# Attention and gated network on one core: a new order of the same operations on all five queues

## The chip, the core and the metric

One core of a Trainium2 chip runs the whole program in one launch. Its engines are TensorE (PE), VectorE (DVE), ScalarE (ACT), GpSimd (POOL) and SyncE (SP), which here only issues DMAs. The metric is the device time of the launch in microseconds; every comparison below uses the same inputs and the same host layout of the weights.

## The reference, cut to what matters

The input x has 8 sequences of 512 tokens and 256 features. Everything is float32.

```python
# per sequence; 16 heads of 64, all 64 features of a head are rotated
h   = layernorm(x) * ln_scale + ln_bias
c_q, c_kv = h @ w_down_q.T, h @ w_down_kv.T          # 128 wide each
q, k, v   = rope(c_q @ w_up_q.T), rope(c_kv @ w_up_k.T), c_kv @ w_up_v.T
a   = softmax(q @ k.T / 8) @ v                       # per head
x1  = layernorm(x + (a @ w_out.T + x))
f   = silu(x1 @ w1 * s1) * (x1 @ w2 * s2)            # 1024 wide
f   = gelu(f @ h1 * sh1); f = gelu(f @ h2 * sh2)
out = layernorm(x1 + f @ w3 * s3)
```

## The kernel before, in words

The program has two stages. The first runs attention over the 8 sequences and leaves x1 in DRAM; the second runs the network over the 8 sequences. The change touches the first stage alone. Most products take their operands as a high and a low part (a rounded copy and what it leaves), so that one f32 product becomes two or three faster ones.

**One head.** For head h PE does four groups of work that repeat 16 times in a sequence: the scores of the *next* head in two halves (`scores`, L612: 4 matmuls of 128x512 each into two banks of `ps_s`), four `transposes` (L632: four 128x128 blocks of the exponentials into one of two `ps_t` banks), and four `values` (L644: two matmuls into `ps_v`). ACT makes the exponentials (`exps`, L734, two halves), copies each transposed block as a high part (`pt_his`, L741) and copies the finished `ps_v` of the head before into `ua` and `ub` (`copy_pv`, L749). DVE takes the negated maxima (`maxes`, L867, two halves) and the low parts of the transposed blocks (`pt_los`, L873). The waits form a chain: maxima wait for scores, exponentials for maxima, transposes of a head for all four exponentials of it, `pt_hi` for the transposes, `pt_lo` for `pt_hi`, values for `pt_lo`; the third and fourth `pt_hi` wait for the first and second values, the third transposes for the first `pt_lo`, and the first values of a head for `copy_pv` of the head before. I call the four steps of a head 0 to 3.

**Pieces in between.** All other work of a sequence is cut into pieces that are set between these steps: `qk` (a rotary projection, w=0 for q and 1 for k, e the even or odd half, g the group of four heads), `v` (a tile of values), `hT` and `c` (turning the normed input, projecting it down), `rb` (turning the reciprocal sums of a pair of heads), `out` (a quarter of half of the output projection). Each such piece is a product into the one bank `ps_m`; `misc` of PE (L550) waits, before it issues a piece, until ACT or DVE has emptied `ps_m` of the piece before. DVE has more pieces: `ln` 1 and 2 (the two layernorms in six pieces of four operations each; layernorm is L159), `rinv` (reciprocals of the sums, and a copy of them spread out), `look` (OR of all network weights, in three chunks per sequence, from which a flag at the end picks the form of the network's products). ACT has `hi` as well (below).

**What sets the order.** Three tables, `PE_PLACES` (L72), `ACT_PLACES` (L90) and `DVE_PLACES` (L108), say for each head and each place between its steps which pieces stand there. In each engine's `body` (L687, L823, L999) a head is a fixed list of steps with `place(h, i)` calls between them. Each engine runs its list strictly in order. `keys` (L358) maps a piece to this, the next or the previous sequence; in the last sequence `IN_LAST` (L132) puts the turning of the network's first input (`x`) and the flag's product at the places of `v` pieces. POOL's `body` (L1087) and SP's `body` (L502) are written out line by line.

**The ring of `hl`.** A group of four heads of q or k is one unit; there are 8 per sequence. POOL multiplies the projections with cosines and sines (`multiply`, L377) and combines them (L388); ACT makes the high part in `hl` (`rope_his`, L757, the piece `hi`); POOL the low part (`rope_los`, L399); SP moves the unit from `hl` to `q_st` or `k_st` with 16 DMAs (`moves`, L422). There is one `hl`, so the next `hi` waits until those DMAs have landed. POOL also adds `ua` and `ub` for each pair of heads (`add_parts`, L1069), for which DVE's part of `rb` waits. The scores of a group wait for its `moves`.

**SP's other work.** Copies of the network weights to DRAM (`copy_w`), the input of the next sequence (`load_xn`), the input again for the residual (`load_xr`, which DVE's `out` pieces of half 0 need), the store of x1 (`store_x1`, which waits for the last piece of `ln` 2 of the sequence before), the chunks for the looks (`load_look`), and in the last sequence the network's first inputs (`load_network`) and weights (`load_weights`). SP's queue is in order too.

Of the kernel before, what the change touches and what calls it, by code (L numbers as in the profile page):

```python
# [61 lines left out]
def nth(b, key):  # L62
# [10 lines left out]
    {3: [('qk', 0, 0, 2)], 6: [('rb', 7)], 8: [('out', 1, 0)], 9: [('qk', 0, 1, 2)]},  # L73
    {2: [('v', 0, 1)], 6: [('qk', 1, 0, 2)], 9: [('qk', 1, 1, 2)]},
    {5: [('out', 1, 1)], 8: [('out', 1, 2)]},
# [6 lines left out]
    {8: [('out', 0, 0)]},  # L82
# [3 lines left out]
    {6: [('out', 0, 2)], 8: [('out', 0, 3)]},  # L86
    {2: [('v', 2, 0)], 5: [('qk', 1, 0, 1)], 8: [('rb', 6)], 9: [('qk', 1, 1, 1)]},
    {8: [('v', 3, 0)]},
]
ACT_PLACES = [  # L90
# [7 lines left out]
    {},  # L98
# [19 lines left out]
    {0: [('rinv', 4)], 6: [('out', 0, 0), ('look', 0)]},  # L118
    {4: [('rb', 4)]},
    {3: [('rinv', 5)], 6: [('out', 0, 1)]},  # L120
    {0: [('look', 1)], 4: [('rb', 5)], 6: [('v', 1, 0)]},
    {4: [('out', 0, 2)], 6: [('rinv', 6)]},
    {0: [('out', 0, 3), ('look', 2)], 2: [('v', 2, 0)], 5: [('rb', 6)]},
    {6: [('rinv', 7), ('v', 3, 0)]},
# [83 lines left out]
def build(nc, x, w_dn, w_upq, w_upk, w_upv, w_o, ln_sb, rope, wf, s1, s2, sh1, sh2, s3, out):  # L208
    x1_dram = nc.dram_tensor("x1_dram", (NB, P, TT * D), F32, kind="Internal").ap()
    w_dram = nc.dram_tensor("w_dram", (P, WF_COLS), F32, kind="Internal").ap()  # L210
    with ExitStack() as keep:
# [206 lines left out]
        def attention_sync(sp):  # L418
# [83 lines left out]
            def body(b, first=False, last=False):  # L502
# [11 lines left out]
                if not first:  # L514
                    store_x1(b - 1)
# [937 lines left out]
```

## Time and profile before

| | us |
|---|---|
| time before, median of 3 runs (1822.64 to 1823.0) | 1822.85 |
| the profiled execution, its own time | 1821.63 |
| its span, from the first to the last instruction | 1819.7 |
| attention, from the start to the network's first matmul | 1147.85 |
| network, from there to the end | 671.85 |

The span lies 1.9 us inside the execution's own time. In the profile, PE is busy 95% of the span, ACT 68%, DVE 64% and POOL 38%; PE's busy time counts each matmul with its latency, so it says less than its gaps. The trace can be read by stretch of time, by line of the kernel, by tile, as a list of waits with what ended them, and as an instruction by instruction timeline. "SPq" is SP's queue of DMA issues.

### The profile page before, as it was taken

How to read it: one execution, taken by the hardware profiler on the slowest of the kernel's cores; microseconds unless marked ns; L12 is line 12 of the kernel's file. 1: busy time of each engine (PE TensorE's matmuls, PEld its weight loads, DVE VectorE, ACT ScalarE, POOL GpSimd, SP SyncE). 2: the span in 40 equal slices, each digit the busy share in tenths (PEclk: the TensorE clock that was granted, in tenths of full speed). 3: DMA queues.
4: the chain of work that ended last, by engine and by line, in shares of the span. 5: the costliest groups of instructions: out<-in, count | busy, mean ns of one | idle time of the engine just before them, and what ended most of it. 6: DMA issues, size and time to landing. Idle time of an engine off the chain costs nothing.

```text
span 1819.7 us, 25238 instructions
## 1 busy us (share of the span) xinstructions
PE 1721.1 (95%) x8513; PEld 1368.2 (75%) x8513; DVE 1157.0 (64%) x2082; ACT 1235.2 (68%) x2494; POOL 697.0 (38%) x500
## 2 busy tenths in 40 slices
PE   4899999999999999999999959899999999999997
PEld 3677767777777777777767737788888888888886
DVE  6777887887888887887887758424142433424142
ACT  3789888888889889888888857434354443434342
POOL 1667667667667666666766730000000000000000
PEclk8999999999999999999999989999999999999999
DMA  5554464464564564554554551500000000000000
GB/s 171 126 135 110 114 153 111 119 151 111 119 154 104 123 154 103 128 148 112 117 150 100 128 148 35 240 12 12 12 24 1 24 1 24 0 24 21 3 12 13
DMA packets 74641, 161.38 MB, mean 89 GB/s; under 512 B 18832, under 2 KB 32400, under 8 KB 73872
## 3 DMA queue, kind: packets, MB, share of 16 engines
q1 hardware_dynamic: 74128, 158.69, 34.3%
q8 instruction: 71, 1.16, 0.3%
q10 hardware_dynamic: 384, 1.05, 0.3%
q14 instruction: 58, 0.48, 0.1%
HBM read 50.61 MB, written 19.92 MB: 39 GB/s over the span
## 4 chain that ended last, share of the span: by engine, by line
PE 61%; SPq 12%; DVE 9%; ACT 6%; issue 4%; DMA 4%; POOL 3%; ACTq 0%; DVEq 0%
PE bank L1214 32%; SPq L415 7%; PE ps_t L641 5%; SPq L412 5%; PE ps_s L628 5%; PE ps_m L600 4%; PE ps_v L654 3%; DVE pt_lo L876 3%; PE bank_y L1214 3%; POOL hl L402 3%; PE ps_v L655 3%; PE ps_m L587 2%; DVE negmax L870 2%; ACT pt_hi L747 2%; DMA k_st<-hl 2%
## 5 line engine op out<-in xcount | busy, mean ns | idle before, releaser
L876 DVE TENSOR_TENSOR pt_lo<-ps_t,pt_hi 128x512 fp32r<-128x512 f32 x512 | 343.8, 685 | 129.0 <-ACT pt_hi L747 125.7
L747 ACT ACTIVATE pt_hi<-ps_t 128x512 fp32r<-128x512 f32 x512 | 298.1, 599 | 90.3 <-PE ps_t L641 63.2
L738 ACT ACTIVATE ex<-ps_s,negmax 128x512 f32<-128x512 f32 x512 | 347.5, 690 | 9.1 <-DVE negmax L870 7.8
L641 PE MATMUL ps_t<-ident,ex 128*128 128x128 f32 x2048 | 311.5, 275 | 7.7 <-DVE pt_lo L876 4.3
L870 DVE TENSOR_REDUCE negmax<-ps_s 128x2 f32<-128x1024 f32 x256 | 311.0, 1215 | 3.9 <-PE ps_s L628 3.9
L641 PEld LDWEIGHTS ps_t<-ident,ex 128*128 128x128 f32 x2048 | 248.1, 141 | 86.8 <-DVE pt_lo L876 21.7
L628 PE MATMUL ps_s<-k_st,q_st 128*128 128x512 f32 x1024 | 300.0, 415 | 4.5 <-DMA k_st<-v_st 4.5
L1320 ACT ACTIVATE whole<-bank,sc 128x512 f32<-128x512 f32 x128 | 88.0, 688 | 281.7 <-PE bank L1214 281.7
L654 PE MATMUL ps_v<-pt_hi,v_st 128*128 128x512 f32 x512 | 242.8, 474 | 19.4 <-DVE pt_lo L876 18.1
L402 POOL TENSOR_TENSOR hl<-rm,hl 128x1024 fp32r<-128x1024 f32 x61 | 147.1, 2411 | 225.6 <-ACT hl L770 225.6
L1214 PE MATMUL bank<-act_b,w_r 128*128 128x512 f32 x1024 | 233.4, 389 | 0.0
L1214 PE MATMUL bank<-act_a,w_r 128*128 128x512 f32 x1024 | 233.4, 389 | 0.0
L1214 PEld LDWEIGHTS bank<-act_b,w_r 128*128 128x128 f32 x1024 | 192.2, 188 | 39.9
L1214 PEld LDWEIGHTS bank<-act_a,w_r 128*128 128x128 f32 x1024 | 192.2, 188 | 39.9
L1347 DVE TENSOR_TENSOR act_a<-whole,act_a 128x512 fp32r<-128x512 f32 x128 | 88.1, 689 | 188.6 <-ACT act_a L1299 187.8
L655 PE MATMUL ps_v<-pt_lo,v_st 128*128 128x512 f32 x512 | 202.8, 396 | 0.0
L628 PEld LDWEIGHTS ps_s<-k_st,q_st 128*128 128x128 f32 x1024 | 177.3, 191 | 30.3 <-issue 4.9
L385 POOL TENSOR_TENSOR rm<-rq,cs 128x512 f32<-128x512 f32 x122 | 158.2, 1297 | 56.7 <-DVE at L996 27.8
L386 POOL TENSOR_TENSOR rm<-rq,cs 128x512 f32<-128x512 f32 x122 | 157.7, 1292 | 0.0
L654 PEld LDWEIGHTS ps_v<-pt_hi,v_st 128*128 128x128 f32 x512 | 97.0, 189 | 65.2 <-DVE pt_lo L876 57.2
L1072 POOL TENSOR_TENSOR ua<-ua,ub 128x512 f32<-128x512 f32 x64 | 82.3, 1285 | 154.8 <-ACT ub L755 154.8
L1347 DVE TENSOR_TENSOR act_b<-whole,act_b 128x512 fp32r<-128x512 f32 x64 | 43.6, 691 | 136.2 <-ACT act_b L1299 136.2
(151 smaller groups left out, 2417.9 us busy)
## 6 DMA issues: line engine op xcount, KB each, us to landing
k_st<-hl SPq DMA_DIRECT2D x496, 128.0 KB, 2.4
q_st<-hl SPq DMA_DIRECT2D x496, 64.0 KB, 2.0
w_dram<-wf SPq DMA_DIRECT2D x16, 512.0 KB, 4.0
xn<-wf SPq DMA_DIRECT2D x16, 512.0 KB, 4.0
w_r<-w_dram SPq DMA_DIRECT2D x2, 4096.0 KB, 16.0
xn<-x SPq DMA_DIRECT2D x8, 512.0 KB, 4.1
xr<-x SPq DMA_DIRECT2D x8, 512.0 KB, 4.4
x_dram<-xr SPq DMA_DIRECT2D x8, 512.0 KB, 3.2
```

The costliest lines, as they stand in the source:

```text
L385: ops.tensor_tensor(rm[:, 2 * e, :], rq[:, e, :], (cos, sin)[e], ALU.mult)
L386: ops.tensor_tensor(rm[:, 2 * e + 1, :], rq[:, e, :], (sin, cos)[e], ALU.mult).then_inc(rope_mul, 1)
L402: ops.tensor_tensor(hl[:, :, 1, :], rm[:, 0:2, :], hl[:, :, 0, :].bitcast(F32), ALU.subtract).then_inc(rope_lo, 1)
L628: ins = nc.tensor.matmul(ps_s[:, t, :], q_st[:, slot, t * P:(t + 1) * P], k_st[:, slot, part, :], start=part == 0, stop=part == 1)
L641: ins = nc.tensor.transpose(ps_t[:, kt % 2, t * P:(t + 1) * P], ex[:, h % 2, t, kt * P:(kt + 1) * P], ident[:])
L654: nc.tensor.matmul(ps_v[:], v_st[:, kt, h, :], pt_hi[:, kt % 2, :], start=kt == 0, stop=False)
L655: nc.tensor.matmul(ps_v[:], v_st[:, kt, h, :], pt_lo[:, kt % 2, :], start=False, stop=kt == TT - 1).then_inc(pv_done, 1)
L738: nc.scalar.activation(ex[:, h % 2, t, :], ps_s[:, t, :], ACT.Exp, bias=negmax[:, h % 2, t:t + 1], accum_out=rsum[:, h, t:t + 1]).then_inc ...
L747: nc.scalar.activation(pt_hi[:, kt % 2, :], ps_t[:, kt % 2, :], ACT.Copy).then_inc(pt_hi_done, 1)
L870: nc.vector.tensor_reduce(negmax[:, h % 2, 2 * pair:2 * pair + 2], ps_s[:, 2 * pair:2 * pair + 2, :], AX.X, ALU.max, negate=True).then_inc ...
L876: nc.vector.tensor_tensor(pt_lo[:, kt % 2, :], ps_t[:, kt % 2, :], pt_hi[:, kt % 2, :].bitcast(F32), ALU.subtract).then_inc(pt_lo_done, 1)
L1214: ins = nc.tensor.matmul(dst, w, xp, start=k + part == 0, stop=k + part == k_tiles)
```

## The change

No operation is added or taken away, no size changes and no buffer is added. The three tables are drawn up anew; some steps change place in the lists of a head; POOL's additions and SP's store, residual load and first look load stand elsewhere; the flag's product leaves `IN_LAST` and comes after the last head. The tables of after stand in full, one line for each of the heads 0 to 15; of the tables of before, PE's lines for heads 1, 5, 8, 13 and 15, in this order, as the text speaks of them. In POOL's list the additions for the pairs 0, 1, 3 and 4 go from behind `rope_los` to in front of it, that for pair 5 in between the two `multiply` of the odd and the even half of unit (1, 0) of the next sequence, that for pair 6 in between those of unit (0, 1):

```diff
 PE_PLACES = [
-    {2: [('v', 0, 1)], 6: [('qk', 1, 0, 2)], 9: [('qk', 1, 1, 2)]},
-    {6: [('v', 2, 1)], 8: [('qk', 1, 0, 3)]},
-    {3: [('qk', 0, 0, 0)], 5: [('v', 0, 0)], 8: [('rb', 3), ('qk', 0, 1, 0)]},
-    {6: [('out', 0, 2)], 8: [('out', 0, 3)]},
-    {8: [('v', 3, 0)]},
...
+    {0: [('v', 0, 1)], 3: [('qk', 0, 0, 2)], 4: [('qk', 0, 1, 2)], 6: [('rb', 7)], 8: [('out', 1, 0)]},
+    {2: [('qk', 1, 0, 2)], 8: [('out', 1, 1)]},
+    {3: [('rb', 0)], 6: [('qk', 1, 1, 2)], 8: [('out', 1, 2)]},
+    {2: [('v', 1, 1)], 8: [('qk', 0, 0, 3)], 9: [('qk', 0, 1, 3)]},
+    {4: [('rb', 1)], 8: [('out', 1, 3)]},
+    {0: [('hT', 0)], 3: [('v', 2, 1)], 8: [('v', 3, 1)]},
+    {2: [('hT', 1)], 4: [('c', 0)], 8: [('rb', 2)], 9: [('qk', 1, 0, 3)]},
+    {2: [('qk', 1, 1, 3)], 8: [('c', 1)]},
+    {4: [('qk', 0, 0, 0)], 7: [('rb', 3)], 8: [('qk', 0, 1, 0)]},
+    {3: [('v', 0, 0)], 8: [('v', 1, 0)]},
+    {6: [('rb', 4)], 8: [('qk', 1, 0, 0)]},
+    {4: [('qk', 1, 1, 0)], 8: [('v', 2, 0)]},
+    {3: [('rb', 5)], 8: [('qk', 0, 0, 1)]},
+    {3: [('out', 0, 0)], 8: [('out', 0, 1)]},
+    {0: [('qk', 0, 1, 1)], 3: [('rb', 6)], 5: [('qk', 1, 0, 1)], 8: [('out', 0, 2)]},
+    {3: [('out', 0, 3)], 5: [('v', 3, 0)], 8: [('qk', 1, 1, 1)]},
 ACT_PLACES = [
+    {0: [('v', 0, 1)], 3: [('qk', 0, 0, 2)], 4: [('qk', 0, 1, 2), ('hi', 1, 1)]},
+    {4: [('qk', 1, 0, 2)]},
+    {4: [('hi', 0, 2), ('qk', 1, 1, 2)]},
+    {2: [('v', 1, 1)], 6: [('qk', 0, 0, 3)], 7: [('qk', 0, 1, 3)]},
+    {4: [('hi', 1, 2)]},
+    {3: [('v', 2, 1)], 7: [('v', 3, 1)]},
+    {4: [('hi', 0, 3), ('c', 0)]},
+    {0: [('qk', 1, 0, 3)], 3: [('qk', 1, 1, 3)], 7: [('c', 1)]},
+    {3: [('hi', 1, 3), ('qk', 0, 0, 0)]},
+    {0: [('qk', 0, 1, 0)], 3: [('v', 0, 0)], 7: [('v', 1, 0)]},
+    {3: [('hi', 0, 0)], 7: [('qk', 1, 0, 0)]},
+    {4: [('qk', 1, 1, 0)], 7: [('v', 2, 0)]},
+    {},
+    {0: [('qk', 0, 0, 1)], 1: [('hi', 1, 0)]},
+    {1: [('qk', 0, 1, 1)], 4: [('qk', 1, 0, 1)], 7: [('hi', 0, 1)]},
+    {4: [('v', 3, 0)], 6: [('qk', 1, 1, 1)]},
 DVE_PLACES = [
+    {0: [('v', 0, 1)], 4: [('rb', 7)], 6: [('out', 1, 0), ('ln', 1, 0)]},
+    {3: [('ln', 1, 1)], 6: [('ln', 1, 2)]},
+    {0: [('rinv', 0), ('out', 1, 1)], 2: [('rb', 0)], 3: [('ln', 1, 3)]},
+    {0: [('out', 1, 2)], 2: [('v', 1, 1)], 6: [('rinv', 1), ('ln', 1, 4), ('ln', 1, 5)]},
+    {3: [('rb', 1)]},
+    {0: [('out', 1, 3), ('ln', 2, 0), ('hT', 0)], 4: [('v', 2, 1)]},
+    {0: [('v', 3, 1)], 1: [('hT', 1), ('rinv', 2)], 4: [('c', 0)], 5: [('rb', 2)], 6: [('look', 0)]},
+    {2: [('rinv', 3)], 6: [('ln', 2, 1), ('c', 1)]},
+    {2: [('ln', 2, 2)], 4: [('rb', 3)]},
+    {0: [('rinv', 4)], 3: [('v', 0, 0)], 6: [('ln', 2, 3), ('ln', 2, 4)]},
+    {2: [('v', 1, 0)], 4: [('rb', 4)]},
+    {0: [('ln', 2, 5)], 3: [('rinv', 5)]},
+    {0: [('v', 2, 0)], 3: [('rb', 5)]},
+    {1: [('rinv', 6)], 3: [('out', 0, 0)]},
+    {0: [('out', 0, 1)], 2: [('rb', 6)]},
+    {0: [('look', 1), ('out', 0, 2)], 2: [('rinv', 7), ('out', 0, 3)], 4: [('v', 3, 0)], 6: [('look', 2)]},
...
-IN_LAST = {("v", 0, 0): ("x", 0), ("v", 1, 0): ("x", 1), ("v", 3, 0): ("flag",)}
+IN_LAST = {("v", 0, 0): ("x", 0), ("v", 1, 0): ("x", 1)}
@@ attention_sync, body @@
...
                 copy_w(b, 2)
+                load_look(b, 0, last)
                 moves(b, 0, 3)
-                if not first:
-                    store_x1(b - 1)
-                load_look(b, 0, last)
-                if not first:
-                    sp.wait_ge(x1_stored, 16 * b)
-                    load_xr(b)
                 moves(b, 1, 3)
                 if last:
                     load_network()
                 load_look(b, 1, last)
+                if not first:
+                    store_x1(b - 1)
                 if not last:
                     moves(b + 1, 0, 0)
+                if not first:
+                    sp.wait_ge(x1_stored, 16 * b)
+                    load_xr(b)
+                if not last:
+                    moves(b + 1, 1, 0)
                 load_look(b, 2, last)
-                if not last:
-                    moves(b + 1, 1, 0)
...
@@ attention_tensor, body @@
...
                 for h in range(H):
+                    place(h, 0)
+                    next_scores(h, 0)
                     transposes(b, h, 0)
-                    place(h, 1)
-                    next_scores(h, 0)
...
                     transposes(b, h, 3)
+                    place(h, 7)
                     values(b, h, 1)
...
             seqs(body, prologue)
+            misc(NB - 1, ("flag",))
@@ attention_scalar, body @@
...
                     place(h, 0)
+                    copy_prev(h)
+                    place(h, 1)
                     pt_his(b, h, 0)
-                    place(h, 1)
-                    copy_prev(h)
...
                     pt_his(b, h, 2)
-                    place(h, 5)
                     pt_his(b, h, 3)
+                    place(h, 6)
                     next_exps(h, 1)
...
@@ attention_vector, body @@
...
                     place(h, 0)
+                    next_maxes(h, 0)
+                    place(h, 1)
                     pt_los(b, h, 0)
-                    place(h, 1)
-                    next_maxes(h, 0)
...
             seqs(body, prologue)
+            misc(NB - 1, ("flag",))
@@ attention_gpsimd, body @@
...
                 combine(pool, nc.gpsimd, b, 0, 2)
+                add_parts(b, 0)
                 rope_los(pool, nc.gpsimd, b, 0, 2)
-                add_parts(b, 0)
...
                     multiply(pool, nc.gpsimd, b + 1, 1, 0, 0)
+                add_parts(b, 5)
                 if not last:
                     multiply(pool, nc.gpsimd, b + 1, 1, 1, 0)
...
```

## Rows read from the trace of the kernel before

**Rows 1.** Windows by sequence: stretch, length, busy PE, PEld, DVE, ACT, POOL, clock, DMA.

```profile
45.55:184.22 138.67, 128.32 (x660) 97.92 (x661) 105.85 (x165) 117.20 (x256) 95.79 (x69) 0.98 0.53 123
184.22:320.49 136.27, 131.16 (x698) 102.22 (x697) 113.17 (x196) 118.56 (x259) 90.06 (x64) 1.00 0.52 126
...
862.41:998.02 135.61, 131.42 (x697) 102.34 (x697) 113.29 (x196) 118.70 (x259) 90.05 (x64) 1.00 0.52 126
998.02:1147.85 149.83, 121.17 (x646) 94.02 (x646) 103.01 (x168) 108.79 (x238) 52.33 (x37) 0.94 0.45 125
```

**Rows 2.** The chain of waits: start us, us, piece.

```profile
299.62 1.73 PE ps_m L600 x8
...
1323.96 68.93 PE bank L1214 x304
```

**Rows 3.** Timeline of PE at the start of the last head: start us, us, instruction.

```profile
1139.50 1.03 PE L641 MATMUL ps_t<-ident,ex 128*128 128x128 f32 x8
```

**Rows 4.** Windows of heads 1, 5, 8 and 13 of one full sequence.

```profile
601.65:609.83 8.18, 7.84 (x43) 6.00 (x41) 7.61 (x14) 7.44 (x17) 5.18 (x5) 1.00 0.84 189
...
636.14:643.88 7.74, 7.16 (x41) 5.54 (x39) 7.58 (x19) 6.91 (x16) 4.53 (x4) 1.00 0.92 195
...
660.53:670.69 10.16, 8.80 (x46) 6.48 (x45) 7.88 (x13) 8.75 (x19) 6.21 (x5) 1.00 0.80 230
...
702.29:711.28 8.99, 8.99 (x49) 7.69 (x49) 7.00 (x12) 7.03 (x16) 4.14 (x4) 1.00 0.80 177
```

**Rows 5.** Timeline of head 8 in the sequence of rows 4.

```profile
667.20 0.66 PE L594 MATMUL ps_m<-ident,rinv_b 128*128 128x128 f32 x4
...
668.19 0.68 DVE L923 TENSOR_TENSOR at<-ps_m,ua 128x512 f32<-128x512 f32 x1
...
668.93 0.50 PE L587 MATMUL ps_m<-c_hi,wqk_hi 128*128 128x512 f32 x1 [1.07 <-DVE at L923]
```

**Rows 6.** Groups by line: count | busy us, mean ns of one | idle before it.

```profile
L738 ACT ACTIVATE ex<-ps_s,negmax 128x512 f32<-128x512 f32 x512 | 347.5, 690 | 9.1 <-DVE negmax L870 7.8
L876 DVE TENSOR_TENSOR pt_lo<-ps_t,pt_hi 128x512 fp32r<-128x512 f32 x512 | 343.8, 685 | 129.0 <-ACT pt_hi L747 125.7
...
L870 DVE TENSOR_REDUCE negmax<-ps_s 128x2 f32<-128x1024 f32 x256 | 311.0, 1215 | 3.9 <-PE ps_s L628 3.9
...
L747 ACT ACTIVATE pt_hi<-ps_t 128x512 fp32r<-128x512 f32 x512 | 298.1, 599 | 90.3 <-PE ps_t L641 63.2 <-PE ps_v L655 23.6
```

**Rows 7.** Timelines of ACT and SP: one turn of the ring of `hl`, heads 4 to 6.

```profile
628.41 1.05 ACT L770 ACTIVATE hl<-rm 128x1024 fp32r<-128x1024 f32 x1
...
631.95 10.03 SPq L415 DMA_DIRECT2D k_st<-hl  x16
...
643.95 1.06 ACT L770 ACTIVATE hl<-rm 128x1024 fp32r<-128x1024 f32 x1
```

**Rows 8.** Timeline of DVE and POOL in head 1 of another sequence.

```profile
466.15 0.16 DVE L171 TENSOR_SCALAR ln_y<-ln_ve 128x4 int32<-128x4 int32 x1
...
466.32 1.30 POOL L385 TENSOR_TENSOR rm<-rq,cs 128x512 f32<-128x512 f32 x1 [0.32 <-ACT rq L792]
466.34 1.29 DVE L171 TENSOR_TENSOR ln_t<-ln_y 128x4 f32<-128x4 f32 x1
```

**Rows 9.** The line of `rinv` copies: least, median, most ns; first, last start.

```profile
L885 DVE COPY rinv_b<-rinv x64: 426/428/1378, 67.1 to 1145.9; 128x512 f32<-128x512 f32 x64
```

**Rows 10.** Timelines of SP and PE in head 8 of the last sequence.

```profile
1081.94 0.58 SPq L494 DMA_DIRECT2D xf<-x_dram  x1
...
1085.82 1.09 PE L605 MATMUL ps_m<-ident,xf 128*128 128x128 f32 x4 [16.82 <-DMA xf<-x_dram]
```

**Rows 11.** Timeline around the flag: the last look, its reduction, the network's first matmuls.

```profile
1130.94 1.14 DVE L1033 TENSOR_TENSOR low_bits<-low_bits,xn 128x512 int32<-128x512 int32 x2
...
1132.58 0.69 DVE L1044 TENSOR_REDUCE low<-low_bits 128x1 f32<-128x512 int32 x1
...
1147.85 2.93 PE L1214 MATMUL bank<-xT,w_r 128*128 128x512 f32 x8 [1.31 <-issue]
```

More of the change, by code:

```diff
@@ L72 @@
 PE_PLACES = [
-    {3: [('qk', 0, 0, 2)], 6: [('rb', 7)], 8: [('out', 1, 0)], 9: [('qk', 0, 1, 2)]},
-    {2: [('v', 0, 1)], 6: [('qk', 1, 0, 2)], 9: [('qk', 1, 1, 2)]},
-    {5: [('out', 1, 1)], 8: [('out', 1, 2)]},
[6 rows of a table removed]
-    {8: [('out', 0, 0)]},
[3 rows of a table removed]
-    {6: [('out', 0, 2)], 8: [('out', 0, 3)]},
-    {2: [('v', 2, 0)], 5: [('qk', 1, 0, 1)], 8: [('rb', 6)], 9: [('qk', 1, 1, 1)]},
-    {8: [('v', 3, 0)]},
[13 rows of a table added]
+    {3: [('out', 0, 0)], 8: [('out', 0, 1)]},
+    {0: [('qk', 0, 1, 1)], 3: [('rb', 6)], 5: [('qk', 1, 0, 1)], 8: [('out', 0, 2)]},
+    {3: [('out', 0, 3)], 5: [('v', 3, 0)], 8: [('qk', 1, 1, 1)]},
 ]
 ACT_PLACES = [
[7 rows of a table removed]
-    {},
[5 rows of a table removed]
-    {},
-    {0: [('hi', 0, 1)], 2: [('v', 2, 0)], 4: [('qk', 1, 0, 1)], 7: [('qk', 1, 1, 1)]},
-    {7: [('v', 3, 0)]},
[12 rows of a table added]
+    {},
[3 rows of a table added]
 ]
 DVE_PLACES = [
[9 rows of a table removed]
[L118 to L124, printed above, removed]
[13 rows of a table added]
+    {1: [('rinv', 6)], 3: [('out', 0, 0)]},
+    {0: [('out', 0, 1)], 2: [('rb', 6)]},
+    {0: [('look', 1), ('out', 0, 2)], 2: [('rinv', 7), ('out', 0, 3)], 4: [('v', 3, 0)], 6: [('look', 2)]},
 ]
@@ L524, in body @@
                 load_look(b, 1, last)
+                if not first:
+                    store_x1(b - 1)
                 if not last:
                     moves(b + 1, 0, 0)
-                load_look(b, 2, last)
+                if not first:
+                    sp.wait_ge(x1_stored, 16 * b)
+                    load_xr(b)
                 if not last:
                     moves(b + 1, 1, 0)
+                load_look(b, 2, last)
                 if not last:
@@ L719, in body @@
                     values(b, h, 3)
-                    place(h, 10)
             seqs(body, prologue)
+            misc(NB - 1, ("flag",))
             last_in_body = before[0]
@@ L1098, in body @@
                 combine(pool, nc.gpsimd, b, 1, 2)
+                add_parts(b, 1)
                 rope_los(pool, nc.gpsimd, b, 1, 2)
-                add_parts(b, 1)
                 multiply(pool, nc.gpsimd, b, 0, 0, 3)
@@ L1108, in body @@
                 combine(pool, nc.gpsimd, b, 1, 3)
+                add_parts(b, 3)
                 rope_los(pool, nc.gpsimd, b, 1, 3)
-                add_parts(b, 3)
                 if not last:
@@ L1116, in body @@
                     combine(pool, nc.gpsimd, b + 1, 0, 0)
+                add_parts(b, 4)
                 if not last:
                     rope_los(pool, nc.gpsimd, b + 1, 0, 0)
-                add_parts(b, 4)
                 if not last:
                     multiply(pool, nc.gpsimd, b + 1, 1, 0, 0)
+                add_parts(b, 5)
                 if not last:
@@ L1127, in body @@
                     rope_los(pool, nc.gpsimd, b + 1, 1, 0)
-                add_parts(b, 5)
                 if not last:
                     multiply(pool, nc.gpsimd, b + 1, 0, 0, 1)
+                add_parts(b, 6)
                 if not last:
@@ L1136, in body @@
                     rope_los(pool, nc.gpsimd, b + 1, 0, 1)
-                add_parts(b, 6)
                 if not last:
```

28 rows, old and new, of tables (ACT_PLACES, DVE_PLACES, PE_PLACES) are left out of this document.

## The prediction

> **What bounds the kernel now.** I read first the windows of the single sequences. From the second to the seventh a sequence takes (998.02 - 184.22) / 6 = 135.6 us [rows 1]; the first is 2 to 3 longer and the last 14 longer, with the lower clock share of 0.94. The reader is to see that PE is busy almost throughout and that no other engine is: ACT 118.6 and DVE 113 of 136. So PE sets the length, and the question is how much of its stretch is waiting that the busy time hides.
>
> Next PE's work by the distance from issue to issue, from the chain of waits and the timeline: a 128x512 matmul takes 68.93 / 304 = 0.227, eight blocks of `out` 1.73 [rows 2], four transposes a bit under half of 1.03, so 0.43 to 0.45 [rows 3]. A sequence has 328 of the first (128 scores, 128 values, 48 for `qk`, 24 for `v`): 74.5. It has 74 groups of four transposes: 32 to 33. Eight `out` pieces: 13.8. Two `c` pieces I put at 1.7, as one `out`. Sum 122 to 123. So 12.5 to 13.5 of 135.6 us are waits and restarts of PE, and that is all that an order of the same work can give back per sequence.
>
> In the windows of single heads the waits are uneven [rows 4]. Head 8 takes 10.16, where its work is 5.4 (scores, transposes, values) and four pieces of 0.69, 0.69, 0.69 and 0.44, so 7.9: 2.3 are lost. Head 13, with two long `out` pieces, is full: 8.99 for 8.9. Heads 1 and 5 lose 0.7 and 0.95.
>
> Where head 8 loses it is plain in its timeline [rows 5]: `rb` 3 and `qk` stand at one place. `rb` is issued at 667.20, DVE's product with it starts at 668.19 and ends at 668.87, and only then, 0.06 later, PE may fill `ps_m` again: it stood idle for 1.07. This is the price of any two neighbours on `ps_m` with little between them. From these rows I take two delays for the working below: 0.3 from the end of PE's row to the reader's start (667.86 to 668.19), 0.06 from the reader's end to PE.
>
> **The new head, step by step.** The durations are those of the groups by line [rows 6]: `pt_hi` 0.6, an exponential 0.69, a maxima half 1.2, `pt_lo` 0.69 (0.1 less from start to start). Count from the end of the last values. Now scores come first (0 to 0.9), then transposes 0 (to 1.35). ACT copies `ps_v` of the head before at once (two copies like `pt_hi`, 0.2 to 1.4), then `pt_hi` 0 can go at 1.55: ACT has no idle time where before it waited for transposes 0 that themselves waited for its own last exponential. DVE takes the maxima first (1.1 to 2.25), `pt_lo` 0 to 2.95. Transposes 2 need that one: they come at 3.05, while PE without pieces would be there at 2.7. So up to 0.35 is lost, unless a piece stands at places 2 to 4. Values 0, `pt_hi` 2, transposes 3, values 1, `pt_hi` 3, `pt_lo` 3 (to 6.4) and values 3 close the head at 7.0. The old order gives 6.9 to 7.0 by the same count, but with ACT as the closed loop; the new one has PE in it, so pieces on PE fill it.
>
> I then ran the 16 heads with the new tables, PE, ACT and DVE side by side, each step at the latest of its own engine and its wait. Lengths of heads 0 to 15: 10.1, 7.9, 8.3, 8.0, 7.7, 7.7, 9.4, 7.4, 7.9, 7.3, 7.7, 7.3, 7.1, 8.9, 9.0, 9.0; together 130.7. The costly ones: head 0 (five pieces, work 9.65; `rb` 7 waits 0.25 behind `qk`); head 6 (work 7.85, loses 1.5: `hT` 1 after `v`, `c` after `hT`, then `qk` 0.45 behind `rb` 2 on DVE, whose own work there is 9.2); head 8 (`qk` still behind `rb` 3, but with values 1 between: 0.5 instead of 1.07, in all 0.65 instead of 2.3); head 10 (`qk` 0.7 behind `rb` 4). Gains are in heads 1, 2, 8, 14 and in those where ACT was the loop; losses in 0, 6 and 15, where pieces are gathered.
>
> The same method on the old heads 1, 5, 8 and 13 gives 8.05, 7.5, 9.6 and 8.9 against 8.18, 7.74, 10.16 and 8.99 [rows 4]: their loss over the work comes out at 3.0 where the trace has 4.0. Scaled by such a third, 6 to 7 us of loss in the new order become 8 to 9.5 on 124: 132 to 134. I take 133.4: **2.2 us less per sequence**, in seven sequences 15 us. Bounds: 130.7 as worked (5 less) and 135.0, if each serial wait adds its 0.2 (0.6 less).
>
> **The ring.** One turn of `hl` takes 15.54 in [rows 7]: `hi` at 628.41, the first DMA at 631.95, sixteen of them for 10.03, landing, the next `hi` at 643.95. Eight turns are 124 at least. In my run the distances of the `hi` pieces are 15.9, 16.4, 15.8, 15.0, 15.3, 21.1, 15.7 and 15.5: five of them within 0.5 of a turn. With the heads as long as I then took them they grow by 0.3 each, so I cost the ring at nothing but for a jitter already inside 133.4; if that cover is gone (heads shorter than I think), ACT waits and the sequence stays at seven turns and the long one, 110 + 21 = 131. So the ring also closes the lower end.
>
> **POOL and SP.** POOL's additions now stand in front of `rope_los`, where POOL has to wait for `hi` anyway; they start when the odd head's copy ends (1.4) and cost 1.3, so DVE's part of `rb` in heads 2, 4, 12 and 14 finds its sum at about 3.2, when it gets there (3.0 to 3.6): 0 to 0.3. SP: `store_x1` now waits for `ln` 2 piece 5 in head 11, and 16 DMAs of the next sequence's q (10.03) queue behind it: they start 2.8 later than they could, into the one long turn (21.1 - 15.5 = 5.6 of slack): nothing. `load_xr` ends about 2.5 before `out` (0, 0) of head 13 needs it: nothing, and each microsecond beyond that would be one of DVE and PE. The look's first load goes ahead of `moves`, which wait for POOL then: nothing.
>
> **Locks.** A norm operation that takes 0.16 took 1.29 when it started 0.02 after an operation of POOL, and ended with it [rows 8]; the copy of `rinv` takes 0.43 at the median and at most 1.38 [rows 9]. In my run most such pieces fall into POOL's waits (`ln` 1 pieces 2 to 5, `ln` 2 pieces 3 to 5, `rinv` 0, 1, 2, 3, 5); `rinv` 4 and 7 and the last look may not. That gives DVE up to 2 us per sequence, of which PE sees little: bounds 0 and 2, taken inside 133.4.
>
> **The last sequence.** PE waits 16.82 in head 8 for the network's first input, whose load SP issues at 1081.94, when the last k unit has been moved [rows 10]. The ring sets that moment, and the ring is not faster. But the `x` piece now stands at place 3 of head 9 instead of place 5 of head 8: about one head's steps, 7.4, are done inside the wait. Bounds 5 and 9. The heads before and behind gain some 2.5 more. Against that, the flag: the last look moves from head 14 [rows 11] to the very end. From its start to the end of the reduction it is 2.33 (1130.94 to 1133.27); PE's product, DVE's two small steps and PE's reading follow. From the start of head 15 to the network's first matmul it was 1147.85 - 1139.50 = 8.35 [rows 3, 11]; now I count 6.8 to the look, 2.4, and 2 for the rest: 11.2, so 2.9 lost (bounds 1 and 4). Last sequence: -7.
>
> **Sum.** -15 - 7 = -22. The profiled execution's 1821.63 would become 1799.6; it stands 1.2 below the median, which I take as the base: 1822.85 - 22 = **1801**. The network is untouched.
>
> **Rivals.** *The ring is the limit.* For it: five of eight distances at a turn's length. Against it: the long turn. Then the body gains up to 0.7 per sequence and the last one its 7: 1811 to 1816. *Nothing is won.* The hand run misses more than a third: heads 0, 6 and 15, where pieces are gathered, give back what 8 and 14 win, and the flag eats the last sequence's gain: 1819 to 1824. *Slower: the looks meet POOL.* They now stand at the end of head 6 and around head 15, where DVE's work (9.2 and 9.4) is already over PE's (7.85 and 8.5), so there every microsecond counts. No row shows a look that starts beside POOL, so the price is bounded by nothing and by the 1.29 of the norm step [rows 8]. From three of the six look operations held up (3.9 against the 2.2 won, and some slack) the sequence is longer than before; with four, 3 longer: 1822.85 + 21 - 7 = 1837. Against it: in my run POOL waits for `hi` during the first two looks. The Trainium skill ("SBUF — State Buffer", Who interferes with whom) says that a DVE instruction with two SBUF inputs, or in a two-port mode, and a GpSimd instruction that reads SBUF exclude each other, and the second to issue waits for all of the first; a look has two such inputs. By that rule, the 1.29 is the likelier end for a look that meets POOL; the trace agrees on the norm step (0.16 against 1.29). *The change does not do what it says*, since another order of pieces is undone by waits: its time is that of the second rival.
>
> **How the numbers follow.** Forecast (1788 to 1810) 0.64, ring 0.14, nothing 0.10, slower 0.12. What a measurement here can tell is about 0.2%, 3.6 us, so faster means under 1819.2. Faster: 0.64 + 0.14 = 0.78; same 0.10; slower 0.12. The range leaves out the slower rival and the tails: 1787 (the lower bound of the body, 130.7 less the ring, and of the last sequence) to 1820.
>
> **What would show it.** Right: full sequences of 132 to 134; head 8 near 8.2 and its wait behind `rb` 3 about 0.5; heads 0, 6 and 15 longer than before; PE's wait for `x` 9 to 11 instead of 16.82; 2 to 4 more between the last values and the network's first matmul. Wrong: `hi` waiting for DMA by over 3 per sequence (ring); looks or `ln` steps of over 1 us (locks); DVE's `out` (0, 0) waiting for `xr`, or sequences of 135 and more.

## The result, and the profile after

The kernel after took 1806.29 us at the median of four runs (1803.78 to 1807.81), against 1822.74 for the kernel before on the same chip: ratio 0.991, 95% interval 0.9892 to 0.9927. The profiled execution took 1807.18, its span is 1805.3, 14.4 less than before (the medians differ by 16.5; the parts below are parts of the 14.4). The windows of the first, the second, the seventh and the last sequence (cut where a head's first transposes start), columns as in [rows 1]:

```profile
45.05:184.26 139.21, 127.09 (x660) 97.54 (x661) 106.70 (x167) 117.26 (x258) 92.86 (x67) 0.99 0.51 120
184.26:317.60 133.34, 131.16 (x698) 103.06 (x696) 112.26 (x196) 117.89 (x259) 90.91 (x65) 1.00 0.53 129
...
853.72:987.95 134.23, 131.42 (x698) 103.02 (x697) 112.23 (x197) 117.91 (x259) 90.91 (x65) 1.00 0.53 128
987.95:1132.78 144.83, 120.02 (x639) 93.20 (x638) 102.25 (x167) 107.15 (x236) 57.14 (x41) 0.95 0.45 122
```

The work is the same, as the busy times show against [rows 1]; what shrank is the rest. A full sequence takes (987.95 - 184.26) / 6 = 133.95 instead of 135.6. In the new order a head's first transposes come behind a piece and a group of scores, so for the first and the last sequence I cut at the end of the last values instead (986.33 and 1129.08 in the timeline). Then the 14.4 are: 1.6 in the first sequence, 10.1 in the next six, 5.6 in the last, less 2.2 between the last values and the network, less 0.7 inside the network.

Four heads of one sequence, cut at the end of the last values too (heads 0, 6, 8, 15):

```profile
718.38:728.82 10.44, 10.35 (x54) 8.03 (x53) 8.29 (x12) 9.44 (x22) 9.08 (x7) 1.00 0.41 97
769.40:778.91 9.51, 9.37 (x48) 6.62 (x47) 8.65 (x14) 8.45 (x18) 3.68 (x2) 1.00 0.63 173
786.80:794.90 8.10, 7.78 (x43) 5.95 (x42) 6.78 (x13) 7.62 (x18) 6.42 (x5) 1.00 0.18 40
842.69:852.11 9.42, 9.28 (x47) 7.22 (x47) 7.69 (x13) 7.19 (x14) 5.42 (x4) 1.00 0.37 92
```

Head 8 lost 2 us, heads 0 and 15, where pieces were gathered, grew. The timeline of head 8 shows the pair of [rows 5] again:

```profile
657.36 0.60 PE L594 MATMUL ps_m<-ident,rinv_b 128*128 128x128 f32 x4
658.00 0.69 DVE L924 TENSOR_TENSOR at<-ps_m,ua 128x512 f32<-128x512 f32 x1 [0.17 <-PE ps_m L594]
...
658.74 0.50 PE L587 MATMUL ps_m<-c_hi,wqk_hi 128*128 128x512 f32 x1 [0.32 <-DVE at L924]
```

DVE still ends only 0.05 ahead of PE's next piece, but PE had values to do in between: it idled 0.32 where it had idled 1.07. The groups by line tell what else turned, against [rows 6]:

```profile
L877 DVE TENSOR_TENSOR pt_lo<-ps_t,pt_hi 128x512 fp32r<-128x512 f32 x512 | 339.6, 684 | 50.0 <-ACT pt_hi L748 47.7
L871 DVE TENSOR_REDUCE negmax<-ps_s 128x2 f32<-128x1024 f32 x256 | 311.5, 1217 | 80.9 <-PE ps_s L628 79.7
...
L748 ACT ACTIVATE pt_hi<-ps_t 128x512 fp32r<-128x512 f32 x512 | 290.7, 598 | 64.4 <-PE ps_v L655 36.7 <-PE ps_t L641 21.5
```

DVE waits for PE's scores (79.7, before 3.9) and no longer for ACT's high parts (47.7, before 125.7), and ACT waits less for transposes (21.5, before 63.2). By these waits PE is in the loop and ACT is not, as the hand run of the new head had it.

The last sequence, timeline around the flag, to be read against [rows 11]:

```profile
1128.38 1.14 DVE L1034 TENSOR_TENSOR low_bits<-low_bits,xn 128x512 int32<-128x512 int32 x2
1129.55 0.43 DVE L1040 TENSOR_SCALAR low_bits<-low_bits 128x512 int32<-128x512 int32 x1
1130.01 0.69 DVE L1045 TENSOR_REDUCE low<-low_bits 128x1 f32<-128x512 int32 x1
...
1130.85 0.27 PE L609 MATMUL ps_m<-ident,low 128*1 128x128 f32 x1 [1.60 <-DVE low L1045]
...
1132.78 3.75 PE L1216 MATMUL bank<-xT,w_r 128*128 128x512 f32 x8 [1.67 <-issue]
```

PE idles 1.60 for the look and 1.67 while it learns the flag, and the network's first eight matmuls take 3.75 instead of 2.93.

### The profile page after: what moved, and what is told of

It is laid out like the page before. It is cut to its first block, busy times and chain, and to the rows that moved or that the text cites. A ratio compares the mean times of both kernels' runs of the same rounds, so it can differ in the third digit from the quotient of the medians.

```text
span 1805.3 us, 25238 instructions
## 1 busy us (share of the span) xinstructions
PE 1720.5 (95%) x8513; PEld 1372.1 (76%) x8513; DVE 1152.7 (64%) x2082; ACT 1229.6 (68%) x2494; POOL 702.7 (39%) x500
## 4 chain that ended last, share of the span: by engine, by line
PE 66%; SPq 12%; DVE 7%; ACT 6%; POOL 3%; issue 3%; DMA 3%; ACTq 0%; DVEq 0%; POOLq 0%
PE bank L1216 32%; PE ps_s L628 7%; SPq L415 7%; PE ps_t L641 6%; SPq L412 5%; PE ps_m L600 4%; PE ps_v L654 4%; PE ps_v L655 3%; PE bank_y L1216 3%; PE ps_m L587 3%; POOL hl L402 3%; DVE negmax L871 2%; ACT ex L739 2%; DVE pt_lo L877 2%; DMA k_st<-hl 2%
## 5 line engine op out<-in xcount | busy, mean ns | idle before, releaser
L877 DVE TENSOR_TENSOR pt_lo<-ps_t,pt_hi 128x512 fp32r<-128x512 f32 x512 | 339.6, 684 | 50.0 <-ACT pt_hi L748 47.7
L871 DVE TENSOR_REDUCE negmax<-ps_s 128x2 f32<-128x1024 f32 x256 | 311.5, 1217 | 80.9 <-PE ps_s L628 79.7
L748 ACT ACTIVATE pt_hi<-ps_t 128x512 fp32r<-128x512 f32 x512 | 290.7, 598 | 64.4 <-PE ps_v L655 36.7
L628 PE MATMUL ps_s<-k_st,q_st 128*128 128x512 f32 x1024 | 292.6, 408 | 6.7 <-DMA k_st<-v_st 5.7
L641 PE MATMUL ps_t<-ident,ex 128*128 128x128 f32 x2048 | 292.8, 273 | 3.6 <-DVE pt_lo L877 3.2
L628 PEld LDWEIGHTS ps_s<-k_st,q_st 128*128 128x128 f32 x1024 | 186.8, 191 | 44.7 <-issue 9.2
L385 POOL TENSOR_TENSOR rm<-rq,cs 128x512 f32<-128x512 f32 x122 | 161.5, 1324 | 88.7 <-ACT rq L793 54.8
L386 POOL TENSOR_TENSOR rm<-rq,cs 128x512 f32<-128x512 f32 x122 | 158.4, 1298 | 0.0
```

The lines of the kernel that those rows point to most:

```text
L385: ops.tensor_tensor(rm[:, 2 * e, :], rq[:, e, :], (cos, sin)[e], ALU.mult)
L386: ops.tensor_tensor(rm[:, 2 * e + 1, :], rq[:, e, :], (sin, cos)[e], ALU.mult).then_inc(rope_mul, 1)
L628: ins = nc.tensor.matmul(ps_s[:, t, :], q_st[:, slot, t * P:(t + 1) * P], k_st[:, slot, part, :], start=part == 0, stop=part == 1)
L641: ins = nc.tensor.transpose(ps_t[:, kt % 2, t * P:(t + 1) * P], ex[:, h % 2, t, kt * P:(kt + 1) * P], ident[:])
L748: nc.scalar.activation(pt_hi[:, kt % 2, :], ps_t[:, kt % 2, :], ACT.Copy).then_inc(pt_hi_done, 1)
L871: nc.vector.tensor_reduce(negmax[:, h % 2, 2 * pair:2 * pair + 2], ps_s[:, 2 * pair:2 * pair + 2, :], AX.X, ALU.max, negate=True).then_inc ...
```

## The experiments

Ratios are to the kernel before on the same chip; before had 1820.7 to 1823.0 at the median in these comparisons.

**Steps alone (steps_only).** The kernel before with the new order of steps in PE, ACT and DVE, and with its old tables, POOL list and SP list:

```diff
-transposes(b, h, 0); place(h, 1); next_scores(h, 0)
+place(h, 1); next_scores(h, 0); transposes(b, h, 0)
-pt_his(b, h, 0); place(h, 1); copy_prev(h)
+copy_prev(h); pt_his(b, h, 0); place(h, 1)
-pt_los(b, h, 0); place(h, 1); next_maxes(h, 0)
+next_maxes(h, 0); pt_los(b, h, 0); place(h, 1)
```

> The kernel before with the new order of the steps inside a head (scores before transposes 0, the copy of ps_v before pt_hi 0, maxima before pt_lo 0) and its own tables, POOL and SP lists. Theory A (steps and tables only gain together): the waits behind rb in head 8 stay, the ACT loop opens, so 0 to 0.7 us less per full sequence: 1817 to 1823. Theory B (the steps are the whole gain): full sequences of 134, 1806 to 1811. Theory C (the tables are the whole gain): 1822 to 1830, full sequences of 135.6 or more.

Measured: 1885.88, ratio 1.0342 (1.0319 to 1.0364): 63 slower, as no theory had it. Heads 2 (11.2 to 13.8, before 9.0), 5 (10.1, before 7.7) and 6 (10.5, before 9.3 to 10.3) grew, each counted from its first transposes to those of the next head. The timelines of heads 2 and 5 (the last line):

```profile
789.45 4.40 DVE L171 TENSOR_SCALAR xn<-xn,ln_mv,ln_y 128x256 f32<-128x256 f32 x4
...
790.08 2.36 POOL L402 TENSOR_TENSOR hl<-rm,hl 128x1024 fp32r<-128x1024 f32 x1 [6.24 <-ACT hl L770]
...
794.51 0.66 PE L641 MATMUL ps_t<-ident,ex 128*128 128x128 f32 x4 [2.08 <-DVE pt_lo L876]
...
819.59 0.59 ACT L754 ACTIVATE ua<-ps_v 64x512 f32<-64x512 f32 x1 [1.95 <-DVE at L923]
```

In head 2 four scalings of the norm, 0.4 each where POOL stands, take 4.4 beside POOL, and the next `pt_lo` and PE stand behind them. In head 5 ACT's copy, now a head's first step, waits for DVE's product of `rb` 1, which the old table puts at the start of that head.

**Tables alone (tables_only).** The kernel after with the old order of steps: the pairs of steps of the diff above change back, the places stay as the new tables want them.

> The kernel after, with the old order of the steps inside a head (transposes 0 first, then scores; pt_hi 0 before the copy of ps_v; pt_lo 0 before the maxima) and the new tables, POOL and SP lists. Theory A (only together): ACT waits for transposes 0 again in every head, about 0.6 in 16 heads, partly hidden: 1815 to 1835. Theory B (the steps are the whole gain): 1820 to 1835, full sequences of 135.5 or more. Theory C (the tables are the whole gain): 1804 to 1810.

Measured: 1863.84, ratio 1.023 (1.0211 to 1.0249), 41 slower. So neither half wins; each loses several times what both win together. Head 2 took 10.93 instead of 8.5, head 8 up to 12.03. In head 2's timeline:

```profile
635.98 2.37 POOL L402 TENSOR_TENSOR hl<-rm,hl 128x1024 fp32r<-128x1024 f32 x1 [1.77 <-ACT hl L771]
...
636.10 2.27 DVE L171 TENSOR_TENSOR ln_t<-ln_t,ln_vh 128x4 f32<-128x4 f32 x1
...
640.15 0.50 PE L654 MATMUL ps_v<-pt_hi,v_st 128*128 128x512 f32 x1 [1.44 <-DVE pt_lo L877]
```

A norm step of 0.15 starts 0.12 after POOL's operation and ends with it.

**The held norm steps freed (tables_free).**

```diff
-    {0: [('rinv', 0), ('out', 1, 1)], 2: [('rb', 0)], 3: [('ln', 1, 3)]},
+    {0: [('rinv', 0), ('out', 1, 1), ('ln', 1, 3)], 2: [('rb', 0)]},
-    {2: [('ln', 2, 2)], 4: [('rb', 3)]},
+    {0: [('ln', 2, 2)], 4: [('rb', 3)]},
```

> The tables of after with the old order of steps (41 us slower than before) and two pieces of DVE's norm moved a few steps forward, into stretches where POOL waits: ln 1 piece 3 from place 3 to place 0 of head 2, ln 2 piece 2 from place 2 to place 0 of head 8. In the run without this, one operation of 128x4 in each of these two pieces took 2.27 and 2.31 us instead of 0.16, from the start to the end of POOL's operation on hl beside it. Theory (the tables alone are slow because their norm operations meet POOL): head 2 falls from 10.93 to 8.4-9.0 in six sequences, head 8 from 12.0 to 8.2-8.7 in about five, together some 30 us: 1829-1842, and no norm operation of over 1 us. Rival (the old steps and the new tables wait for each other elsewhere, and a held norm operation is covered): heads 2 and 8 shorten by under 0.7, 1857-1864.

Measured: 1840.17, ratio 1.0107 (1.0092 to 1.0123): 24 of the 41 back by two moved pieces (21 against the kernel before, which was itself 2.3 lower in this comparison). Head 2 fell to 9.07, head 8 to 8.29, and no norm operation of a full sequence is over 1 us. The locks were over half of what the tables alone lost; the rest is spread, head 0 (12.0, in the kernel after 10.5) having the largest part, and its cause stays open.

**Two pieces of the steps alone mended (steps_mended).**

```diff
-{8: [('out', 1, 3)], 10: [('rb', 1)]}, DVE: 6: [('out', 1, 3), ...], next head 0: [('rb', 1)]
+{8: [('out', 1, 3)], 9: [('rb', 1)]},  DVE: 5: [('out', 1, 3)], 6: [('rb', 1), ...]
-{1: [('ln', 1, 5)], 3: [('out', 1, 1)]},
+{0: [('ln', 1, 5)], 3: [('out', 1, 1)]},
```

> The new order of steps with the old tables (63 us slower than before), and two pieces moved: ln 1 piece 5 (four scalings, of which one took 2.5 and one 1.35 us instead of 0.4 beside POOL) from place 1 to place 0 of head 2, ahead of the maxima and of POOL's operation on hl; and rb 1 from the end of head 4 to its last but one place, with DVE's product ahead of head 5 instead of in it (there ACT's copy of ps_v, now the first step of a head, waited 1.95 for that product). Theory (the new steps are slow with the old tables because pieces stand behind the new steps that free buffers, or meet POOL): head 2 from 11.2-13.8 to 10-11, head 5 from 10.1 to 8.2-8.8, so 3.5-4.5 per sequence, 1854-1862. Rival (the loss is spread over all heads): heads 2 and 5 give back under 1.5 together, 1875-1886.

Measured: 1867.29, ratio 1.0251 (1.0234 to 1.0268): 18.6 back, between the two. Head 2 fell to 11.28, head 5 only to 9.41, since ACT's copy there still waited 1.24 for the product, and head 4 grew by 0.4. The mechanism stands, its share is about a third; the rest I did not take apart, so what most of the 63 comes from stays open.

**One held norm step of the kernel before freed (norm_moved).** `ln` 1 piece 2 from place 0 to place 6 of head 1.

> The kernel before with ln 1 piece 2 moved from the start to the end of head 1, so that its one operation of 1.29 us (0.16 where POOL stands) no longer starts beside POOL. If a held norm operation is worth what it holds DVE: head 1 falls from 8.18 to 7.2-7.6, -0.6 to -1 in each of seven sequences, 1816-1819. If it is covered there, as my prediction had it (DVE has 0.7 of room in head 1): 1821-1824, and the same lengths of heads 1 and 2 together within 0.3.

Measured: 1823.97, ratio 1.0014 (1.0004 to 1.0025): nothing gained. Head 1 stayed at 8.17, head 2 went from 9.03 to 9.31. Here the held step lay in DVE's slack, and moving it out of POOL's way cost more than it gave.

**POOL's additions behind the low part again (adds_back).** The low part is `rope_los`. The kernel after with:

```diff
-                add_parts(b, 0)
                 rope_los(pool, nc.gpsimd, b, 0, 2)
+                add_parts(b, 0)
```

and the same for the pairs 1, 3 and 4.

> The kernel after with POOL's additions for the pairs 0, 1, 3 and 4 again behind the low part of the unit, as before. The additions then end 2.4 later, and DVE's product of rb with them. If the place ahead matters: DVE waits up to 2 for the sum at rb 0, 1, 3 and 4, and PE's pieces behind rb with it: +2 to 4 per sequence, 1820-1835. If the slack of the pieces around holds it: within 0.5 per sequence, 1803-1810; a gain of up to 0.5 per sequence is open too, since the low part no longer waits for the copies of ACT (the ring).

Measured: 1956.46, ratio 1.0744 (1.0727 to 1.0761): 150 slower than after, far outside what I expected. The timeline of head 2:

```profile
686.30 2.34 POOL L402 TENSOR_TENSOR hl<-rm,hl 128x1024 fp32r<-128x1024 f32 x1 [6.06 <-ACT hl L771]
688.60 1.26 POOL L1074 TENSOR_TENSOR ua<-ua,ub 128x512 f32<-128x512 f32 x1
...
689.96 0.69 DVE L924 TENSOR_TENSOR at<-ps_m,ua 128x512 f32<-128x512 f32 x1 [5.72 <-POOL ua L1074]
...
690.70 0.80 PE L587 MATMUL ps_m<-c_hi,wqk_hi 128*128 128x512 f32 x1 [5.17 <-DVE at L924]
```

The sum stood ready to be made while POOL waited 6.06 for ACT's high part, which stands later in the same head than the `rb` that needs the sum. DVE waited 124.3 for POOL in 31 such products; in the kernel after it never waits for one. I had counted only the 2.4 of POOL's own operation, not what POOL waits for ahead of it. The other 26 of the 150 are not taken apart; TensorE's clock is one candidate, as the 3.3 behind the wait shown ran at a granted clock of 0.51, and the whole run at 0.964 (0.989 after).

**A longer turn of the ring (ring_after).** One small DMA more in the middle of each unit's moves.

> The kernel after, with one more small DMA issued by SP in the middle of each unit's moves, so that a turn of hl is some 0.6 longer. In the trace of after, eight turns of hl take 16.5, 16.4, 15.8, 15.9, 15.9, 21.2, 16.0 and 16.4. If the ring is the limit of the sequence: seven of eight turns grow by the 0.6, +4.2 to 4.8 per sequence, 1835-1840. If it is a side condition with little room (four turns stand within 0.4 of the ring's own length): +0.7 to 1.5 per sequence, 1811-1817. If it is covered: under +0.3 per sequence, 1805-1809.

Measured: 1828.0, ratio 1.0031 (1.0021 to 1.0041): 21.7 slower than after, between the first two cases. By source line, ACT's high part in the kernel after and, below, in this one (idle time in us, and how many times):

```profile
  DMA k_st<-hl: 10.8, 16
  DMA q_st<-hl: 4.0, 6
```

```profile
  DMA k_st<-hl: 24.5, 27
  DMA q_st<-hl: 12.3, 12
```

The waits grew from 14.8 to 36.8, by 22.0, and the time by 21.7: each microsecond more of ACT's wait for the ring came with one more of time.

**The looks almost away (looks_small).** In the first seven sequences each look reads 8 columns, so most of the network's weights are not looked at:

```diff
-                        to = min(width - n * CHUNK, CHUNK)
+                        to = min(width - n * CHUNK, CHUNK) if last else 8
```

> The kernel after, with each of the six look operations of the first seven sequences over 8 columns instead of 512 or 256, so that only part of the network's weights is looked at (the form chosen is the same for these weights). It takes some 3.5 to 4 us of DVE from a sequence, of which 0.7 is the operation that POOL holds up. If DVE sets the length of heads 6, 15 and 0, where the looks stand: 1 to 2.5 less per sequence, 1788-1799. If PE covers it there: under 0.5 per sequence, 1803-1807.

Measured: 1804.69, ratio 0.9903 (0.9887 to 0.9918), which the interval cannot tell from after. Heads 6 and 15 came to 9.73 and 9.29 (9.77 and 9.44 after).

**The network's input later (x_late).**

```diff
-IN_LAST = {("v", 0, 0): ("x", 0), ("v", 1, 0): ("x", 1)}
+IN_LAST = {("v", 2, 0): ("x", 0), ("v", 3, 0): ("x", 1)}
```

> The kernel after, in which the last sequence turns the network's first input at the places of v 2 (head 11) and v 3 (head 15) instead of v 0 and v 1 (head 9). Theory: the 11.8 us that PE waits there are all wait for one DMA that the ring of hl sets, and nothing later needs the piece early: 1806.3 less 11 to 13, so 1793 to 1795.5. Rival: the wait moves on to the next thing that the ring or the network's load holds up, less than 4 us gained: over 1802.

Measured: 1793.36, ratio 0.9842 (0.9824 to 0.9861): the whole wait is gone, and with its 11.83 about 1 more. In the kernel after PE went on behind the wait at a granted clock of 0.50 (3.6 us), where four matmuls of the scores took 2.06 for the 1.08 ahead of it. The load's issue and PE's turning in the kernel after, from the timelines of SP and PE:

```profile
1070.40 0.58 SPq L494 DMA_DIRECT2D xf<-x_dram  x1
...
1075.42 1.09 PE L605 MATMUL ps_m<-ident,xf 128*128 128x128 f32 x4 [11.83 <-DMA xf<-x_dram]
```

**The looks of the last sequence earlier (looks_early).** In the last sequence alone, the second and third look in heads 11 and 13.

> The kernel after, in which the last sequence alone takes its second and third look in heads 11 and 13 instead of head 15. Theory: the flag costs 11.2 us from the start of head 15 to the network's first matmul, 8.3 before; with the look out of the way 2.5 to 3 us less: 1803.3 to 1803.8. Rival: PE's start of the network hangs on the network's weights or on the last values, under 1 us gained: over 1805.3.

Measured: 1805.29, ratio 0.9902 (0.9884 to 0.9919), 1.0 less than after, which the intervals don't tell apart. In its profile the theory holds at the seam: from the last values to the network's first matmul it takes 1.7 less, and the network 2.4 less, as it starts at the upper clock (below). About half of that went elsewhere: the look in head 11 cost 1.3 there, and the six full sequences took 1.0 more, as they did in x_late's profile (0.9), where they are not changed either.

**The flag between the values again (flag_inside).** x_late, and in the last sequence:

```diff
+PE:  if last and (h, i) == (15, 9): misc(b, ("flag",))
+DVE: if last and (h, i) in ((12, 6), (13, 6)): look(1 or 2)
+     if last and (h, i) == (15, 6): misc(b, ("flag",))
```

The two looks and the flag's product leave the places that they had in the kernel after.

> x_late (the network's input two pieces later, 1793.4) and in the last sequence the second and third look at the ends of heads 12 and 13, where DVE waits 1.8 and 1.4 for scores, with the flag's product ahead of the last values of head 15 instead of behind them. Theory (the flag costs because its chain of product, two small steps and PE's reading stands behind the last values): from the start of head 15 to the network's first matmul 8.2-8.9 instead of 11.2-11.5, heads 13 and 14 at most 0.8 longer: 1790.5-1791.5. Rival (the network's first matmul is set by something else, the load of its weights): it starts within 0.5 of x_late's, 1792.5-1794.

Measured: 1787.38, ratio 0.9808 (0.9794 to 0.9823): faster than both kernels and than expected. (The kernel before was 2.3 lower here than in x_late's comparison, so some 3.7 of the 6.0 below x_late are the change.) From the start of head 15 to the network it takes 8.94 (11.16 after). The network's first matmuls run at full clock, and the network is 2.5 shorter than in x_late's profile, which the expectation had not counted; the heads of the last sequence took 0.8 back. Timeline of PE:

```profile
1114.06 0.27 PE L609 MATMUL ps_m<-ident,low 128*1 128x128 f32 x1
1114.25 0.50 PE L654 MATMUL ps_v<-pt_hi,v_st 128*128 128x512 f32 x1
...
1115.99 2.08 PE L1222 MATMUL bank<-xT,w_r 128*128 128x512 f32 x8 [1.01 <-issue]
```

**The held copies freed (locks_clear).** flag_inside with `rinv` 4 at place 0 of head 10 (it was head 9) and `rinv` 7 at place 4 of head 15 (it was 2).

> flag_inside (1787.4) with the two copies of reciprocals that POOL still held up moved to places where POOL waits: rinv 4 from the start of head 9 to the start of head 10, rinv 7 from place 2 to place 4 of head 15. They took 0.9 to 1.55 instead of 0.43 in the sequences where they met POOL. If a held copy is worth a part of what it holds: -0.2 to -0.6 per sequence, 1783-1786. If it is covered like the held norm operation of the kernel before: 1786-1789.

Measured: 1785.72, ratio 0.9803 (0.979 to 0.9816): the ratio does not differ from flag_inside's. In flag_inside's profile only `rinv` 4 was still held, in seven sequences (0.9 to 1.0 instead of 0.43); here none of these is. So the run tells of half a microsecond of DVE per sequence, less than its expectation says.

## Why the prediction came out as it did

**Direction and size.** 1801 was forecast with 1787 to 1820, and 1806.3 came. The mechanisms were mostly right; two terms of the sum were too large: the first seven sequences gave 11.7 for 15, the last one 3.4 for 7, and the network, put at nothing, took 0.7 back. Neither of the rivals without a gain came.

**The full sequence: -2.2 forecast, -1.7 measured** (133.95 for 133.4). By hand the heads gave 130.7. Measured between the ends of the last values of one head and the next, as a mean of the six sequences, they are 10.5, 8.2, 8.5, 8.05, 7.7, 7.9, 9.8, 7.9, 8.1, 7.4, 7.9, 7.4, 7.2, 8.9, 9.1 and 9.4: eleven within about 0.2, while head 1 misses by 0.3 and heads 0, 6, 7 and 15 by 0.4 to 0.5. In the kernel before they were 9.55, 8.2, 9.0, 8.3, 8.5, 8.2, 9.7, 7.3, 10.3, 7.35, 8.5, 7.9, 8.0, 9.0, 8.9 and 7.0. So heads 2 to 5, 8 and 10 to 12 gave 5.9, and 0, 7 and 15 took 3.9 of it back.

The term that failed is "I cost the ring at nothing". The ring makes ACT wait 14.8 in the whole run (17.5 before), and ring_after shows such waits paid in full. By sequence, the first has 3.6 of them, the next six 1.5 each (2.7 before). That is not quite half of the 3.3 between the hand run and the trace; that these waits are paid at the same rate is inferred from the 22 that were added. The rest, which the prediction met by scaling its losses by a third, is not taken apart: in heads 1 and 7, which miss too, ACT has no wait for the ring. If the waits were paid in full before as well, up to 1.2 of the 1.7 gained may be a shorter wait for the ring; no run separates that. Two sums of the prediction do not hold by themselves: it scaled on 124, where the work had come to 122 to 123, and seven turns of 15.54 with the long one are 130, not 131. The rival "the ring is the limit" is not right: of a turn lengthened by some 0.6 eight times, a full sequence paid 2.8.

**Head by head.** Head 8 was forecast at 7.9 to 8.2 and took 8.1; its wait behind `rb` 3 was 0.5 by count, 0.32 of idle matmul time came. Heads 0 and 15 grew as forecast (from 9.55 to 10.5 and from 7.0 to 9.4), head 6 hardly (9.7 to 9.8). Heads 1 and 14 were named among the gains and gave none (8.2 in both kernels; 8.9 became 9.1).

**The last sequence: -7 forecast, -3.4 measured** to the network's first matmul. The wait for `x` shrank by 5.0, not by 7.4; at 11.83 it lies just outside the 9 to 11 that were to show the forecast right. The load is issued at the same moment of the sequence as before, 84 in, as forecast. But PE reached the piece 6.3 later than before, not 7.4, and the load took 1.1 longer from issue to use (5.0, before 3.9 by [rows 10]). The heads around gave 1.2 and not 2.5. The flag cost 2.8 (11.16 against 8.35 from the start of head 15), forecast 2.9. What the sum had not in it is 0.7 in the network, whose start ran longer at the lower clock (0.52 over 5.7; before, 0.66 over 3.2).

**POOL and SP.** The additions cost nothing, as forecast, since DVE never waits for a sum; adds_back shows what that place is worth under the new tables, 150. Behind SP's later store, the first DMA of the long turn comes 5.95 after its high part, where most turns have 3.5, and that turn of 21.2 had room for it; no run puts the store back.

**Locks.** All norm steps are free, and `rinv` 4, `rinv` 7 and the last look are those held up, as forecast. In the timeline the look meets POOL with its second operation:

```profile
717.67 2.12 DVE L1034 TENSOR_TENSOR low_bits<-low_bits,xn 128x512 int32<-128x512 int32 x2
718.13 1.38 POOL L385 TENSOR_TENSOR rm<-rq,cs 128x512 f32<-128x512 f32 x1 [3.38 <-ACT rq L793]
```

The two took 2.12 instead of the 1.14 of the same look in the last sequence, where POOL stands. The second, of 256 columns, took 1.41 instead of 0.43 and ended 0.28 after POOL's did. The Trainium skill ("SBUF — State Buffer", Who interferes with whom) has the later of two such instructions wait for all of the earlier one, and the trace agrees. The rival "slower: the looks meet POOL" did not come for two reasons: one of six operations was held in a sequence, not three or more, and looks_small shows that even all of the looks' time in heads 6 and 15 is covered: 3.5 to 4 us of DVE less per sequence gave 1.6 in the whole run at most. "There every microsecond counts" was wrong. "PE sees little" of the locks was right for the kernel before (norm_moved) and for `rinv` 4 in the new order (locks_clear), but not as a rule: in tables_free freeing one held step gave 1.9 in head 2 and freeing two gave 3.7 in head 8, more than the 2.8 that they were held.

**"The change does not do what it says".** It does, but only whole: steps alone +63, tables alone +41, all but four of POOL's additions +135, the whole -16.

## What to carry to other kernels

Where several queues run written lists in order, the order of steps and the places of pieces are one design: test them together, and be ready for half a redesign to lose several times what the whole wins. Before moving an instruction, write down what the instruction ahead of it on its queue waits for; a wait that stands ahead of a small operation (POOL's 6.06 ahead of an addition of 1.3) is its real price. A held or shortened operation is worth what the engine behind it is late, from nothing to more than its own length, so look first for who stands behind it; and at the end of a stage move the last serial chain (a flag, a late load) into the work ahead of it.

## What the runs showed of the hardware

A short stall at the seam of two stages can cost more than its length. In windows (granted clock third from the end of a row), the kernel after, then flag_inside:

```profile
1118.00:1130.80 12.80, 10.06 (x51) 7.28 (x50) 9.67 (x17) 7.18 (x14) 0.25 (x1) 1.00 0.68 271
1130.80:1136.50 5.70, 3.99 (x10) 2.95 (x11) 0.42 (x2) 1.58 (x2) 1.01 (x1) 0.52 0.93 400
```

```profile
1103.00:1115.90 12.90, 10.92 (x57) 7.85 (x55) 7.79 (x15) 7.47 (x16) 0.00 (x0) 1.00 1.00 406
1115.90:1121.00 5.10, 5.01 (x24) 4.17 (x25) 1.64 (x3) 3.58 (x5) 1.28 (x1) 1.00 1.03 440
```

After 1.60 and 1.67 of idling around the flag, TensorE went on at 0.52 on average, almost wholly at the lower of its two levels (1.2 of 2.4 GHz), and eight matmuls took 3.75; after one gap of 1.01 it kept the upper one, and they took 2.08. The last gap alone does not tell which it will be. In looks_early (first line) one of 1.69 left the upper level in place; in the kernel before (second line, a window) gaps of 0.90 and 1.31 were followed by 0.66:

```profile
1132.81 2.06 PE L1220 MATMUL bank<-xT,w_r 128*128 128x512 f32 x8 [1.69 <-issue]
```

```profile
1147.80:1151.00 3.20, 3.15 (x10) 2.50 (x11) 0.00 (x0) 1.83 (x2) 1.29 (x1) 0.66 1.14 492
```

A held DVE step of a few values ends with POOL's operation beside it: 1.29 beside a multiplication of 1.30 [rows 8], 2.27 beside the low part of `hl` of 2.37. Scalings by two per-partition values were held too (four took 4.40 beside POOL, where one takes 0.4).
